# A fused four-layer kernel: the two halves of the heads in different rows of the array, scores and weights in turn, four slots, additions in batch order

**Trace summary.** The page is one execution under the profiler, slowest core; times in us unless marked ns, Lnnn a source line. Parts: engine busy times, 40 slices in busy tenths (PEclk is TensorE's granted clock), DMA queues, the critical chain, the costliest instruction groups (busy, mean ns, idle before and its releaser), DMA issues.

```text
span 2142.4 us, 42233 instructions
## 1 busy us (share of the span) xinstructions
PE 1678.5 (78%) x14899; PEld 1192.4 (56%) x14902; DVE 1221.5 (57%) x3695; ACT 1054.0 (49%) x2173; POOL 715.9 (33%) x1202
## 2 busy tenths in 40 slices
PE   1778879999958898888999897766657778578434
PEld 0445546767736676664555566655434577467322
DVE  4556655444257667765777664454566642465567
ACT  3445543433326555563555455444334566377456
POOL 5453300200053222213355313252566620621450
PEclk9877889999969889897999999889656799789755
DMA  7555639030025546441222212245554222311100
GB/s 191 123 101 118 127 87 305 23 57 0 1 42 107 108 83 118 88 100 53 52 69 68 58 55 72 71 120 139 161 119 115 68 70 89 89 60 50 43 21 20
DMA packets 189754, 184.44 MB, mean 86 GB/s; under 512 B 29508, under 2 KB 177924, under 8 KB 183556
## 3 DMA queue, kind: packets, MB, share of 16 engines
q1 hardware_dynamic: 180540, 145.04, 29.3%
q10 hardware_dynamic: 816, 19.92, 3.0%
q0 software_dynamic: 8192, 16.79, 2.6%
HBM read 119.47 MB, written 80.74 MB: 93 GB/s over the span
## 4 chain that ended last, share of the span: by engine, by line
PE 28%; DVE 9%; DMA 9%; POOL 9%; issue 7%; ACT 5%; SPq 4%; DVEq 1%; ACTq 0%; POOLq 0%
PE psb L1763 20%; PE psb L1762 4%; DMA Q<-mT 4%; SPq L2808 3%; PE psb L1775 3%; POOL tok_rows L2731 2%; DMA vraw<-in_ctx 2%; POOL KS L2737 2%; DMA K<-tok_rows 1%; POOL K L2737 1%; DVE mneg L2152 1%; DVE X L2349 1%; DVE st L2109 1%; PE psb L1859 1%; ACT HB L2531 0%
## 5 line engine op out<-in xcount | busy, mean ns | idle before, releaser
L2152 DVE TENSOR_REDUCE mneg<-psb 128x4 f32<-128x512 f32 (+1 forms) x576 | 387.6, 684 | 223.3 <-PE psb L1763 220.0
L2531 ACT ACTIVATE HB<-psb 128x512 f32<-128x512 f32 x384 | 222.4, 596 | 186.8 <-PE psb L1763 185.5
L1763 PE MATMUL psb<-Q,K 99*128 99x128 bf16 (+1 forms) x1664 | 250.9, 287 | 75.4 <-DMA Q<-mT 70.2
L1763 PEld LDWEIGHTS psb<-Q,K 99*128 99x128 bf16 (+1 forms) x1664 | 186.3, 136 | 123.4 <-issue 96.1
L1763 PE MATMUL psb<-K,Q 96*128 96x128 bf16 x1280 | 190.3, 252 | 82.3 <-DMA Q<-sc_q 43.7
L2760 POOL TENSOR_SCALAR rs<-mv 128x2 f32<-128x2 f32 (+1 forms) x96 | 21.8, 227 | 622.6 <-DVE mv L2112 613.5
L2531 ACT ACTIVATE HB<-psb,bias 128x512 f32<-128x512 f32 x192 | 131.2, 684 | 166.9 <-PE psb L1763 165.9
L1763 PEld LDWEIGHTS psb<-K,Q 96*128 96x128 bf16 x1280 | 114.4, 112 | 138.5 <-issue 62.0
L1763 PE MATMUL psb<-HB,VA 128*9 128x128 f32 (+1 forms) x2560 | 151.4, 316 | 10.2 <-ACT OE L2536 9.8
L1763 PE MATMUL psb<-KS,Q 96*128 96x128 bf16 x1024 | 148.2, 234 | 11.9 <-DVE mneg L2152 11.5
L1763 PE MATMUL psb<-HB,VS 128*9 128x128 f32 (+1 forms) x2048 | 109.0, 287 | 0.3 <-ACT OE L2536 0.3
(11 more groups left out here) (487 smaller groups left out, 3868.9 us busy)
## 6 DMA issues: line engine op xcount, KB each, us to landing
tok_rows<-in_zero ACTq DMA_DIRECT2D x16, 1152.0 KB, 30.3
K<-sc_k SPq DMA_DIRECT2D x32, 384.0 KB, 5.1
Q<-sc_q SPq DMA_DIRECT2D x32, 384.0 KB
sc_q<-comp SPq DMA_DIRECT2D x48, 192.0 KB, 2.6
K<-tok_rows SPq DMA_DIRECT2D x72, 128.0 KB, 2.1
sc_q<-comp SPq DMA_DIRECT2D x48, 128.0 KB, 2.4
vraw<-in_ctx SPq DMA_DIRECT2D x48, 128.0 KB
KS<-sc_s SPq DMA_DIRECT2D x16, 384.0 KB
```

Of the source, the lines that this page charges most:

```text
L1763: return pe.e.matmul(out, w, x, start=start, stop=stop, skip_group_check=True)
L2152: t = e.tensor_reduce(m.mneg[:, s.b % 4, s.i * A.per:(s.i + 1) * A.per], PSB[s.use.bank].rearrange("p (h k) -> p h k", h=A.per), AX.X, ALU ...
L2531: a.done(act(m.HB[:, s.slot, :], PSB[s.use.bank], ACT.Exp, bias=bz), s.use.drained)
```

**Old kernel.**

- median of 3 runs: 2148.65 us (2146.74 to 2150.01)
- the profiled execution: 2144.4 us, span 2142.4 us
- busy share: PE 78%, PEld 56%, DVE 57%, ACT 49%, POOL 33%
- mean granted TensorE clock: 0.853
- 225 to 300 us (first attention): PE 63.58 of 75 us, DVE 46.25, clock 0.88, DMA share 0.44
- 844.89 to 846.63 us: SyncE issues three loads of 384 KB and one of 128 KB
- 1050 to 1125 us (causal attention beside experts): PE 74.34 of 75 us, DVE 55.97, clock 1.00
- 1500 to 1575 us (third attention): PE 48.01 of 75 us, DVE 45.66, clock 0.64, DMA share 0.61

**Task.**

```python
x = x + tanh(g_xattn[0]) * L0_xattn(ctx, norm(x), b, seq_len)   # 16 heads of 8, plus a bias and a mask of the keys
x = x + tanh(g_ffn[0])   * L0_ffn(norm(x), ...)                 # 128 -> 512 -> 512 -> 512 -> 128
x = x + tanh(g_xattn[1]) * L1_xattn(norm(x), ctx, ...)          # 16 heads of 8, keys of the context and of x itself
x = x + tanh(g_ffn[1])   * L1_ffn(norm(x), ...)                 # causal attention, 16 heads of 4, then 2 of 8 experts
x = x + tanh(g_xattn[2]) * L2_xattn(ctx, norm(x), mask, b)      # 8 heads of 16, plus a mask
x = x + tanh(g_ffn[2])   * L2_ffn(norm(x), ...)                 # 2 of 8 experts, 128 -> 512 -> 128
x = x + tanh(g_xattn[3]) * L3_xattn(norm(x), ctx, lens, ...)    # projection and a scan over patches
x = x + tanh(g_ffn[3])   * L3_ffn(norm(x), ...)                 # gated, quantized, 128 -> 512 -> 128

# an attention, for each of 32 batches of 128 tokens and each head:
logits = einsum('bhqd,bhkd->bhqk', Q, K) + b
out = einsum('bhqk,bhkd->bhqd', softmax(logits), V)
```

**Modification.** With 16 heads, heads 0 to 7 stand in rows 0 to 47 of a slot (maxima in 48 to 50) and heads 8 to 15 in rows 64 to 111 (maxima in 112 to 114); a slot is half as wide. A step in which both kinds of unit are there issues one unit of scores and one of weights together, of different halves, product by product in turn. There are four slots for every attention, two transfers of maxima for three (one with 8 heads), and two transfers per load of Q or K rows. The zero padding and its clears go, as does the clear of the third slot. In the third expert layer the additions to x run in the order of the batches in one chain, where each lane had its own.

```diff
...
-    def place(self, tile, at, H):
-        w = 256 * H
-        return tile[:, at * w // 4096, at * w % 4096:at * w % 4096 + w]
+    def place(self, tile, at):
+        o = 2048 * (at % 2)
+        return tile[:, at // 2, o:o + 2048]
...
-        self.R = 48 // H
+        self.R = 4
+
+        self.n_rows, self.halves = (96, 1) if dh == 16 else (48, 2)
...
+        self.flip = self.n_s // 2 if self.halves == 2 else 0
...
+    def max_rows(self, half):
+
+        o = 64 * half + self.n_rows
+        return slice(o, o + 3)
...
+        def s_unit(b, n, beside=False):
+
+            i = n ^ A.flip
+            nsc[0] += 1
+            u = use((nsc[0] - 1) % 2, "dve")
+            do("scores", A=A, b=b, i=i, use=u, rows=prepped[b // 2]["qk"], bias=(t_biasT, t_const), beside=beside)
+            return P.steps[-1]
...
+        def both(b, n):
+            st_first(b - lag)
+            s_first(b)
+            s = s_unit(b, n, True)
+            r = st_unit(b - lag, n, s)
+            if n == n_s - 1:
+                s_last(b, s.use)
+            return r
...
-            mT_free[k] = ready_m[b] = dma(f"dma_m{k}", 3)
-
-        def st_unit(b, i):
+            mT_free[k] = ready_m[b] = dma(f"dma_m{k}", A.halves)
...
+                if A.flip and lag <= tstep < B:
+                    tasks.append([lambda i=i: both(tstep, i) for i in range(n_s)])
+                    times = 2
+                else:
+                    if tstep < B:
+                        tasks.append([lambda i=i: s_only(tstep, i) for i in range(n_s)])
+                    if tstep >= lag:
+                        tasks.append([lambda i=i: st_only(tstep - lag, i) for i in range(n_st)])
...
-            add(lanes[g % len(lanes)], [*[(lambda b=b: add2(b), lambda b=b: got2.get(b, ())) for b in range(4 * g, 4 * g + 4)], *own(g)], 1)
+            first, *others = own(g)
+            add(lanes[g % len(lanes)], [(lambda g=g, f=first: f() if 4 * g + 3 in added2 else False, ()), *others], 1)
+        chain([(lambda b=b: add2(b), lambda b=b: got2.get(b, ())) for b in range(16 * h, 16 * h + 16)], 1)
...
-    o = 256 * h + 128 * b2
-    return m.place(tile, A.at(p), A.H)[0:rows_, o:o + 128]
+    half, at_ = divmod(h, 8)
+    o = 256 * at_ + 128 * b2
+    return m.place(tile, A.at(p))[64 * half:64 * half + A.n_rows + rows_, o:o + 128]
...
+                yield matmul(o, heads(m.Q8, p, A, b2, h, 0, m), heads(tiles[kb], p, A, b2, h, 0, m), hh == 0 and kb == 0, s.last, False)
...
+    def weight_products(s):
+
+        A, p, b2 = s.A, s.b // 2, s.b % 2
+        tile = ([m.K8] * A.ctx + [m.KS] * A.own)[s.kb]
+        for hh in range(4):
+            h = 4 * s.G + hh
+            yield matmul(PSB[s.use.bank][:, 128 * hh:128 * hh + 128], heads(tile, p, A, b2, h, 3, m), heads(m.Q8, p, A, b2, h, 3, m), hh == 0, not A.causal, False)
+
+    def weights(s):
+        pe.wait_ge(s.use.before, s.maxima)
+        if s.scores is None:
+            *_, t = weight_products(s)
+        else:
+
+            pe.wait_ge(s.scores.use.before, s.scores.rows)
+            for t1, t in zip(score_products(s.scores), weight_products(s)):
+                pass
+            score_mask(s.scores, t1)
...
-    def slot2_clear(s):
-        g.wait_ge(s.need)
-        clear(m.Q8, 2, False, count())
-        clear(m.K8, 2, True, count())
-        clear(m.KS, 2, True, count())
...
-            load(name, dst[0:6 * A.dh, :], sc[p].rearrange("c (d h) t -> (c d) (h t)", d=A.dh))
+            for half in range(2):
+                src = sc[p].rearrange("c (d h) t -> (c d) h t", d=A.dh)[:, 8 * half:8 * half + 8, :]
+                load(name, dst[64 * half:64 * half + 6 * A.dh, :].rearrange("r (h t) -> r h t", h=8), src)
...
+        for half in range(A.halves):
+            dst = m.place(m.Q8, A.at(s.b // 2))[A.max_rows(half), :].rearrange("c (h t) -> c h t", h=8)[:, :, o:o + 128]
+            if True:
+                load(f"m{s.k}", dst, m.mT[24 * half:24 * half + 24, s.k, :])
...
```

More of the change, by code:

```diff
@@ L107, in reckon @@
         "parts_store": lambda: (("sp", 1500 * len(s.dests)),),
-        "rows_load": lambda: (("sp", 1100 if A.dh == 16 else 600),),
+        "rows_load": lambda: (("sp", 1100),),
         "k_load": lambda: (("sp", 450),),
@@ L111, in reckon @@
         "v_copy": lambda: (("dve", 330),),
-        "scores": lambda: (("pe", 230 + (220 if A.bias_i is not None or A.causal else 0)), ("dve", 720)),
+        "scores": lambda: (("pe", (230 if not s.beside else 130) + (220 if A.bias_i is not None or A.causal else 0)), ("dve", 720)),
         "max_parts": lambda: (("dve", 1050),),
-        "max_rows": lambda: (("pe", 130), ("act", 290), ("sp", 1800)),
-        "weights": lambda: (("pe", 230 + (220 if A.causal else 0)), ("act", 640 if A.bias_i is None else 720)),
+        "max_rows": lambda: (("pe", 130), ("act", 290), ("sp", 650 * A.halves)),
+        "weights": lambda: (("pe", (230 if not s.scores else 130) + (220 if A.causal else 0)), ("act", 640 if A.bias_i is None else 720)),
         "sums": lambda: (("pe", 560 * len(s.blocks)),),
@@ L125, in reckon @@
         "x1_v": lambda: (("pe", 450), ("act", 400)),
-        "ks_clear": lambda: (("pool", 7500),),
+        "ks_clear": lambda: (("pool", 3500),),
         "vs_ones": lambda: (("pool", 6000 if s.q is None else 1550),),
         "va_ones": lambda: (("pool", 1550),),
-        "slot2_clear": lambda: (("pool", 18000),),
         "k8_ones": lambda: (("act", 3500),),
@@ L613, in make_plan @@
     comp_free = [None] * 4
-    q8_free, k8_free, ks_free = [None] * 3, [None] * 3, [None] * 3
+    q8_free, k8_free, ks_free = [None] * 4, [None] * 4, [None] * 4
     vs_free = [None] * 4
@@ L667, in make_plan @@
     t_tg = inc("act", "tanh_gates")
-    clear2 = inc("act", "clear_act"), inc("act", "clear_act"), inc("act", "clear_act")
-    q8_free[2], k8_free[2] = clear2[0], clear2[2]
-    q8_free[1], k8_free[1] = inc("dve", "clear_dve"), inc("dve", "clear_dve")
+    k8_free[0], k8_free[1] = inc("dve", "clear_dve"), inc("dve", "clear_dve")
     t_const = inc("dve", "consts")
-    q8_free[0], k8_free[0] = inc("pool", "clear_pool"), inc("pool", "clear_pool")
+    k8_free[2], k8_free[3] = inc("pool", "clear_pool"), inc("pool", "clear_pool")
     va_free[:] = [inc("pool", "clear_pool")] * 4
@@ L722, in load_rows @@
     def load_rows(A, tile, name, sc, p, need):
-        n = 2 if A.dh == 16 else 1
+        n = 2
         do("rows_load", A=A, tile=tile, name=name, sc=sc, p=p, need=need)
@@ L750, in attention, with s_first, s_last, s_only @@
         pv_done, st_done = set(), set()
-        nst = [0]
+        nst, nsc = [0], [0]
         pv_use = {}
[L754 to L764, removed]
+        def s_first(b):
+            fill(P.bank_free.get(nsc[0] % 2), prepped[b // 2]["qk"])
+        def s_unit(b, n, beside=False):
[4 more added lines that the diff above has]
+            return P.steps[-1]
+        def s_last(b, u):
+            k = b % 4
+            flush(("m", b - 4))
+            t = inc("dve", "max_parts")
+            do("max_parts", A=A, b=b, k=k, need=u.drained, free=mcb_free[k], done=t)
+            soon(lambda: m_turn(b, t), t, 0, ("m", b), m_turn)
+        def s_only(b, n):
+            s_first(b)
+            s = s_unit(b, n)
+            if n == n_s - 1:
+                s_last(b, s.use)
+        def st_only(b, i):
+            st_first(b)
+            return st_unit(b, i)
+        def both(b, n):
+            st_first(b - lag)
+            s_first(b)
+            s = s_unit(b, n, True)
+            r = st_unit(b - lag, n, s)
+            if n == n_s - 1:
+                s_last(b, s.use)
+            return r
         def m_turn(b, t):
@@ L770, in m_turn, with st_first, st_unit @@
             mcb_free[k] = u.full
-            mT_free[k] = ready_m[b] = dma(f"dma_m{k}", 3)
-        def st_unit(b, i):
+            mT_free[k] = ready_m[b] = dma(f"dma_m{k}", A.halves)
+        def st_first(b):
+            flush(("m", b))
+            fill(ready_m[b], P.bank_free.get(2 + nst[0] % 2), pt_free[nst[0] % A.slots])
+        def st_unit(b, i, scores=None):
             p, b2 = divmod(b, 2)
             G, kb = divmod(i, A.nkb)
-            flush(("m", b))
-            fill(ready_m[b], P.bank_free.get(2 + nst[0] % 2), pt_free[nst[0] % A.slots])
             n = nst[0]
@@ L781, in st_unit @@
             slot = n % A.slots
-            do("weights", A=A, b=b, G=G, kb=kb, use=u, slot=slot, maxima=ready_m[b], free=pt_free[slot], const=t_const, bias=t_biasT)
+            do("weights", A=A, b=b, G=G, kb=kb, use=u, slot=slot, maxima=ready_m[b], free=pt_free[slot], const=t_const, bias=t_biasT,
+               scores=scores)
             if b2 == 1 and i == n_st - 1:
@@ L888, in go @@
                 hook(tstep)
[L889 to L893, removed]
+                tasks, times = [], 1
+                if A.flip and lag <= tstep < B:
[6 more added lines that the diff above has]
+                        tasks.append([lambda i=i: st_only(tstep - lag, i) for i in range(n_st)])
```

(90 more changed lines are left out.)

2 lines of the change are left out of this document (removed).

**Forecast.** The prediction took TensorE to set the pace in the attention stages most of the time, the rest being waits for row maxima. Gains of 8 + 30 + 15 = 53 us gave 2096 us, range 2050 to 2145 us.

**After the run.** New time over old: 0.9543, so faster.

The changed kernel took 2055.37 us (median of 4, 2035.62 to 2063.91) against 2149.33 us before (2146.74 to 2157.78): a ratio of 0.9543, interval 0.947 to 0.9617, 94 us less. The profiled execution took 2063.91 us, its span 2062.1 us, 80 us less than that of the kernel before.

The account below looks back on a forecast made before the run.

Parts of the forecast that it names:

- The two halves run side by side: Attention stages: products in rows 0 to 63 and 64 to 127 overlap, saving 0.22 us a pair at the full clock.
- small sums that stand in different columns: Basis for the overlap: eight f32 records take 0.34 us, where four bf16 score products take 0.23 us.
- a stage with a full-height mask: First and causal attention: the mask costs one more change of array shape, about 0.1 us, so a pair gains 0.12 us.
- the cut to the second attention: Second attention: half the steps wait for maxima behind 1.3 MB of loads, so 30 of 62 us were taken.
- The shorter issue of the maxima: Second attention, steps held by maxima: they gain only two transfers for three, 1.77 to 1.2 us.
- The zero for clears, slots and additions: Fewer clears, fewer slots in the third attention and the new order of additions: together set at zero.
- 7 us for its slots: Third attention, part of the slower case: it waits 7 us longer for its four slots.
- The first attention was to gain 8 us: First attention: 120 pairs at 0.12 us over a clock near 0.85 give 17 us, of which 8 were taken.
- The causal attention was to gain 15 us: Causal attention: 120 pairs at 0.12 us over a clock near 0.85 give 17 us; 15 entered the sum.
- The way to the other side: Halves do not overlap, shape changes cost 28 us, third attention waits 7 us longer: 2184 us; chance of slower 0.14.
- The warning that the clock could eat gain: Whole kernel: a less busy TensorE could be granted a lower clock, eating the gain; no size given.

**Why the prediction was right, and where it was wrong.**

Forecast were 2096 us, 2050 to 2145, faster; measured were 2055.37 us for 2149.33. The direction and the range held; of a gain of 94 us only 53 were forecast, with a low edge that the result barely clears. The errors go both ways, so the total is closer than its terms, and that part is luck: by stretches of the profiled executions, 80 us apart, the second attention gained 86 us where 30 were forecast, the first lost 19 where 8 were to be gained.

The main cause of the gain: a score product of one half of the heads and a weight product of the other run beside each other in the array. In the trace each two start together, and a set of sixteen products and sixteen sums takes 1.10 us for 1.56. With both units of a pair put in the same half, and nothing else changed, the two shortest of four runs took 2166.56 and 2199.03 us, a ratio to the kernel before of 1.0186 (1.0094 to 1.0278): all of the gain is lost. Not all of that loss is the overlap itself, as the clock fell with it (0.69 for 0.94 in the causal attention, 108 us longer there). At a like clock, TensorE's lower level for the whole stage, the first attention took 313.8 us with both units in one half and 271.8 us with the halves beside each other. The second cause is the end of most waits for row maxima in the second attention: that stage took 348.0 us before, 283.8 us without the overlap and 262.3 us with it, so 64 of its 86 us come from slots, loads and the clock, not from the overlap.

"The two halves run side by side" was right, and so was the size: 0.22 us a pair at the full clock was forecast, (1.56 - 1.10) / 2 = 0.23 us was measured. For a stage with a full-height mask 0.12 us was forecast; the causal attention's pair went from 1.33 us (1092.95 to 1094.28 us before) to 1.20 us (1021.07 to 1022.27 us after), 0.13 us. The overlap was inferred from small sums that stand in different columns, and the change uses different rows: an analogy, and it held. The Trainium skill, page "TensorEngine Tiling (Array Packing)", section "Key Properties", says that a change of tiling mode drains the engine; the trace agrees: about 0.15 us pass from the last start of a product to the mask or the sums behind it, where products stand 0.05 us apart.

The step that failed is the cut to the second attention: half of its steps were to stay held by the wait for the maxima, so that of 62 us for the overlap only 30 arrive. It had two errors. It took the wait as given, with the loads of rows in front of the maxima as before. They land sooner now: a load of K rows is two transfers of 192 KB with a median of 3.7 us to landing in this stage, where it was one of 384 KB with 4.9 us; the maxima that were followed landed 4.2 us after their issue for 8.2; and TensorE's waits for maxima fell from 33.3 us to at most 11.2. Where 384 KB were added in ten pairs of batches, they were about 26 us again and the stage took 288.5 us, 26 more. And the fourth slot stands nowhere in the sum for this stage: with three slots in it alone it took 304.9 us, 43 more, which is a gain of 43 us on before, nearer to the 30 forecast. The shorter issue of the maxima, 1.2 us for 1.77 in the forecast, was 1.44 us.

The zero for clears, slots and additions was wrong in two of its parts, which nearly cancel. The additions in batch order shorten the stretch after the third attention: 459.3 us before and 465.1 us with the additions by lane, 437.7 to 444.5 us in six kernels without. The third attention takes 255.6 us for 243.3, and 254.8 to 256.2 us in the six other kernels; the forecast had 7 us for its slots only among its risks. It also took in more matmul records (1431 for 1360), so how much of the 12 us is the attention's own stays open.

The first attention was to gain 8 us and lost 19, because TensorE stood at its lower level, 1.2 GHz, for most of it, and before for less than half. Its mask product, 379 ns long at the full clock and 610 at the lower, gives the level; the clock that the profile prints does not, as its records begin late. Stage and mean length of the mask product, before and in five kernels with this same first attention:

| kernel | first attention, us | mask product, ns |
|---|---|---|
| before | 246.4 | 465 |
| three slots in the second attention | 235.2 | 505 |
| more load in the second attention | 243.2 | 529 |
| changed | 265.5 | 587 |
| additions by lane | 269.7 | 605 |
| products of a unit four and four | 271.8 | 610 |

The stage is shorter than before in two of the five executions, and its length follows the clock that an execution gets. The waits for maxima hardly changed in it, 36.1 us before and 29.7 after; for them the forecast had held back half of the gain of this stage.

The causal attention was to gain 15 us. From its start to the start of the third attention, experts' work included, it was 461.8 us before and 447.6 after, 14 less; the third attention then takes 12 us more. The causal attention by itself grew from 299.7 to 306.0 us, with 11.3 us of waiting for maxima that it did not have before, and took in more of the experts' work (2913 matmul records for 2838).

The way to the other side that the prediction named, no overlap and extra changes of shape, at 2184 us, lies beside what the runs with both units in one half took, 2166.56 and 2199.03 us. That is the same number by another path: it was priced as 28 us lost in the second attention, and there the run was 64 us shorter than before, while the first and the causal attention, in a profiled execution of 2241.17 us, were 67 and 114 us longer at a low clock. The warning that the clock could eat gain came true in the first attention. Its reason, a less busy TensorE, is not shown: with both units in one half TensorE was busy for 295 of 314 us there and stood at the lower level just so.

Open stay what sets the level that an execution gets, what the fourth slot does exactly (with three, TensorE waits 35.5 us for VectorE in 76 pieces, and not for transfers), how much of the sooner landing is the rows' place and how much the size of a transfer, and what the halves bring in the second attention with three slots, where the clock fell to 0.62.

**What to carry to other kernels.**

Contractions that fill less than half of the array (48 and 51 rows here) and are padded to its height can be put in its two halves and run in pairs; look in the trace for starts that coincide, and count one more change of shape per unit with a full-height matmul. When such a gain is cut because of a wait, ask first whether the same change moves what ends the wait: here one slot less and 384 KB more load per pair of batches took back 43 and 26 us of an 86 us gain, and taking the overlap away took back 21. Where work is handed over in order, the order of side work can be worth as much as arithmetic (15 to 21 us here with the same busy times). And where a profile prints a clock, look whether its records reach over the stretch: the length of one kind of matmul tells the level where they do not.

**What was not expected of the hardware.**

Products of two halves run beside each other even when they are issued four and four: the kernel with that order took 2061.32 us, and sixteen products took 0.56 us where they took 0.55 us issued in turn. The Trainium skill, page "TensorE: Matmul & The Clock Gate", section "The mechanism", has matmuls start in the order in which they were issued, with only weight loads pulled ahead. For products in different rows this run differs, and the measurement decides.

TensorE can be busy all the time and stay at 1.2 GHz: in the first attention after the change it was busy 75.00 of 75 us from 225 to 300 us at a clock of 0.50, while in the feed-forward layer it was busy 75.00 of 75 us at 1.00. With both units in one half the causal attention ran 246 us in one piece at the lower level and was 108 us longer; ahead of it lay 28.6 us between the stages with TensorE busy for 21.8 us of them.

What sets the level in such a stretch no run here shows. Two stretches of the changed kernel, the first attention and the feed-forward layer:

```profile
225.00:300.00 75.00, 75.00 (x698) 30.36 (x690) 44.11 (x122) 36.58 (x66) 16.95 (x36) 0.50 0.39 91
...
375.00:450.00 75.00, 75.00 (x302) 54.19 (x302) 32.11 (x74) 29.31 (x46) 14.24 (x28) 1.00 0.37 110
```
